# Another order of norm, rank masks and first places around a front's last tile

### Which function is being tuned?

```python
h = tok(x)                                  # 8 images x 64 patches, 768 -> 192
h = h + attn(layernorm(h))                  # 12 heads, rotary, causal
# ffn on xt = layernorm(h), 512 tokens:
scores = softmax(xt @ gate_w.T)             # 32 experts
topk_w, topk_idx = top_k(scores, 2)
h1 = gelu(xt @ W1[e] + b1[e])               # 192 -> 512
h2 = gelu(h1 @ W2[e] + b2[e])               # 512 -> 512
out = (h2 @ W3[e] + b3[e]) @ Wl[e] + bl[e]  # 512 -> 64 -> 192
h = h + sum over the two experts of topk_w * out
```

### What does the change do?

On VectorE the last tile's residual goes in front of the third tile's norm, the third rank mask in front of the fourth choice, and the first two tiles' places behind that choice. On TensorE the third rank goes in front of the fourth gate. No instruction is added or taken away.

```diff
                 if stage is ln2_b and t == 2:
                     choose(0)
+                    ln2_a(3)
                 if stage is ln2_b and t == 3:
                     ranked(0)
                     choose(1)
-                stage(t)
+                if not (stage is ln2_a and t == 3):
+                    stage(t)
             choose(2)
             ranked(1)
+            ranked(2)
+            choose(3)
             place(0, 2)
-            choose(3)
-            ranked(2)
             ranked(3)
             place(2, 2)
...
             xn2_t(3)
             gather(0, 0)
             gather(0, 1)
+            rank(2)
             gate(3)
-            rank(2)
             gather(1, 0)
             gather(1, 1)
             rank(3)
```

### What does the profiler show before the change?

The page is one execution under the profiler, slowest core; times in us unless marked ns, Lnnn a source line. Parts: engine busy times, 40 slices in busy tenths (PEclk is TensorE's granted clock), DMA queues, the critical chain, the costliest instruction groups (busy, mean ns, idle before and its releaser), DMA issues.

```text
span 200.5 us, 4377 instructions
## 1 busy us (share of the span) xinstructions
PE 188.5 (94%) x1564; PEld 115.2 (57%) x1566; DVE 126.9 (63%) x420; ACT 84.4 (42%) x211; POOL 50.9 (25%) x80
## 2 busy tenths in 40 slices
PE   7689997899999998999999999999999999999990
PEld 7577654578864443466466566565555655544580
DVE  0227798778977655856446445455898964765573
ACT  2203668663528335155254254353363453433120
POOL 8313430013367377783000000000000000002750
PEclk9999999999999999999999999999999999999999
DMA  5899999999412399999999999999999999960222
GB/s 204 286 391 402 436 379 425 402 442 376 143 41 82 86 325 434 398 405 431 400 443 418 417 431 406 432 275 387 412 428 416 421 400 416 434 246 23 61 62 82
DMA packets 19297, 65.65 MB, mean 327 GB/s; under 512 B 2323, under 2 KB 11473, under 8 KB 17102
## 3 DMA queue, kind: packets, MB, share of 16 engines
q1 hardware_dynamic: 17742, 63.22, 80.0%
q0 software_dynamic: 1536, 2.19, 3.5%
HBM read 59.87 MB, written 6.49 MB: 331 GB/s over the span
## 4 chain that ended last, share of the span: by engine, by line
PE 77%; DVE 9%; issue 4%; DMA 4%; SPq 1%; POOL 1%; ACT 0%; DVEq 0%; POOLq 0%
PE bank L1423 28%; PE bank L1408 9%; PE bank L1390 8%; PE bank L1444 6%; PE bank L1398 5%; DMA xp<-in_xp 4%; PE bank L1463 2%; PE bank L1129 2%; PE bank L1518 2%; PE bank L1148 1%; PE bank L1270 1%; PE bank L1315 1%; PE bank L1149 1%; PE bank L1351 1%; PE bank L1504 1%
## 5 line engine op out<-in xcount | busy, mean ns | idle before, releaser
L1423 PE MATMUL bank<-ring,xp 128*64 128x512 f32 x240 | 57.1, 597 | 0.0
L1423 PEld LDWEIGHTS bank<-ring,xp 128*64 128x64 f32 x240 | 24.4, 137 | 18.3 <-issue 10.6
L864 DVE TENSOR_TENSOR xp<-bank,biases 128x512 f32<-128x512 f32 x32 | 22.0, 691 | 15.9 <-PE bank L1408 15.5
L482 POOL DMA_INDIRECT qk_area<-results_d,sl x8 | 8.0, 1006 | 93.9 <-issue 93.9
L956 DVE COPY wt<-bank 64x96 f32<-64x96 f32 x60 | 15.3, 255 | 22.6 <-PE bank L1463 21.7
L596 ACT ACTIVATE xp<-bank 128x512 f32<-128x512 f32 x16 | 9.6, 597 | 33.1 <-PE bank L1423 33.1
L1408 PE MATMUL bank<-cst,xp 128*128 128x128 f32 x128 | 21.0, 286 | 0.5 <-ACT xp L591 0.4
L600 ACT ACTIVATE xp<-xp 128x512 f32<-128x512 f32 x15 | 9.5, 631 | 24.6 <-DVE xp L864 24.6
L1408 PEld LDWEIGHTS bank<-cst,xp 128*128 128x128 f32 x128 | 13.4, 140 | 10.1 <-issue 7.3
L1390 PE MATMUL bank<-ring,wt 128*64 128x256 f32 x128 | 17.3, 392 | 0.2 <-DVE xt L859 0.2
L1129 PE MATMUL bank<-wt,xp 128*128 128x192 f32 x48 | 8.9, 335 | 2.8 <-DMA xp<-in_xp 2.7
(11 more groups left out here) (236 smaller groups left out, 338.9 us busy)
## 6 DMA issues: line engine op xcount, KB each, us to landing
ring<-in_experts SPq DMA_DIRECT2D x16, 2048.0 KB, 16.6
ring<-in_experts SPq DMA_DIRECT2D x16, 768.0 KB, 15.8
ring<-in_experts SPq DMA_DIRECT2D x16, 352.0 KB, 12.5
slots_d<-blank SPq DMA_DIRECT2D x2, 1536.0 KB, 22.8
xp<-in_xp SPq DMA_DIRECT2D x4, 384.0 KB, 7.6
kx<-slots_d SPq DMA_DIRECT2D x15, 96.0 KB, 15.5
results_d<-wt SPq DMA_DIRECT2D x14, 96.0 KB, 11.8
ring<-in_experts SPq DMA_DIRECT2D x1, 1024.0 KB, 17.4
```

What stands on the lines that cost most here:

```text
L864: dve.tensor_tensor(out[:].rearrange("p (k s) -> p k s", s=CAP), bank_[:].rearrange("p (k s) -> p k s", s=CAP), pair_bias(pair, k).to_broa ...
L1423: last = mm(out[q, :], hidden[:, k, q], ring[:, s, c:c + HID], start=k == 0, stop=k == HT - 1)
```

### How fast was the old version?

| | before |
|---|---|
| time of the runs, median | 202.65 us |
| time of the profiled execution | 202.35 us |
| its span | 200.5 us |
| TensorE busy | 188.5 us (94%) |
| VectorE busy | 126.9 us (63%) |
| ScalarE busy | 84.4 us (42%) |
| GpSimd busy | 50.9 us (25%) |
| chain that ended last, TensorE's share | 77% |
| chain that ended last, VectorE's share | 9% |

### What was predicted before the run?

TensorE was taken to set the end: its last 140 us are one nearly gapless chain, so delaying its first expert layer delays the end. 0.6 + 0.2 = 0.8 us more gave 203.5 us, range 202.7 to 204.8.

### What happened to the run time?

Change in run time: +0.55%.

The changed kernel took 204.18 us (median of 20 executions, 202.56 to 207.48), the kernel before 202.83 us (median of 20, 201.75 to 204.51). The ratio is 1.0055, 95% interval 1.003 to 1.008: slower by about 1.1 us. A ratio that stands with an interval leaves out executions that lie over 1.5% above the fastest of their kernel (here those of 206.46 and 207.48 us, two of the six with the lowest TensorE clock), so it can understate a loss that comes in only part of the executions.

The account below looks back on a forecast made before the run.

Parts of the forecast that it names:

- the outcome forecast as likeliest: Whole kernel: time within 0.5% of the kernel before, chance 0.50; slower by over 0.5% had 0.43, faster 0.07.
- The third norm: VectorE, front: last residual goes first, so the norm moves from 49.23 to about 50.0; third choice about 0.2 us late.
- the gate of the last tile: Front: VectorE waits some 0.7 us for the third rank, so this gate, at 53.51 before, comes about 0.9 us later.
- The first expert layer: TensorE, end of the front: net of the new orders, this layer starts about 0.6 us later.
- 0.3 us back: TensorE, front: third mask is ready early, its gather no longer waits for it, which gives back 0.3 us.
- waiting for the third unit's rows: TensorE: SyncE's issue moves from 68.0 to 70.4, a load takes some 2 us, so 0 to 0.5 us is added.
- Weights were said to have slack: SyncE's loads: issue of the next rows and weights shifts by 2.4 us, but weights have slack; no cost given.
- The sum: Whole kernel: 0.6 + 0.2 = 0.8 us more, 203.5 us.
- The step that failed: TensorE, front: transposes, warming products and third gate follow some 0.7 us later; VectorE fills that time with other work.
- The strongest way to a faster kernel: TensorE, front: gathers back to back once third mask is early, third gate not really late; about 0.5 us sooner, 202.1 us.

### Why was the prediction right, and where its reasons were not?

The forecast was 0.8 us more, 203.5 us, between 202.7 and 204.8 us. Measured were 204.18 us and a ratio of 1.0055, so the direction and the range held, though the outcome forecast as likeliest, within 0.5% of the kernel before, was just missed.

The main cause of the measured loss: the last tile's residual ahead of the third norm leaves TensorE idle for 0.81 us, and behind this gap the granted clock falls from full to half in part of the executions. With two warming products put into the gap, and nothing else changed, 0 of 36 executions (of two kernels) had a mean clock of 0.983 or less, against 11 of 32 of the changed kernel and 0 of 71 of the kernel before; the changed kernel's median fell from 205.22 to 203.55 us beside it. A variant with the first places in front, which has the same gap, went from 1.0171 to 1.0003 of the time before with the same two products. What is left with the gap filled is 1.0026 and 1.0006 of the time before in two sets, that is 0.1 to 0.5 us of the measured 1.1 us. Averages over all executions say the same: 204.49 us for the changed kernel (32), 203.52 us for its filled form (24), 203.12 us for the kernel before (71), so about 1.0 of 1.4 us went with the gap. And where the mean clock was 0.995 or more, the changed kernel averaged 203.13 us (10 executions) and the kernel before 202.78 us (53): at full clock its order costs about 0.4 us, with the caution that these executions are picked afterwards. Not shown: a trace of the changed kernel itself with the fall behind this gap. Both of its profiled executions had the gap and kept the clock there; the fall was seen in the trace of a kernel in which only the residual was moved (0.78, 0.50 and 0.87 in three stretches of 2 us) and of the variant with the first places in front (0.50 for 8 us and more). The intervals of the changed kernel's ratio and of its filled form's overlap as well; it is the clocks and the variant that separate.

Point by point, measured from TensorE's last output projection on:

- The third norm was to come about 0.8 us later and VectorE's third choice about 0.2 us later. They came 0.80 and 0.20 us later.
- With the third rank mask ahead of the fourth choice, the gate of the last tile was to come about 0.9 us later, with VectorE waiting some 0.7 us for the third rank. It came 0.81 us later, and the wait was 0.57 us.
- The first expert layer was to start about 0.6 us later. It was 0.45 us: 10.90 us behind the projection, against 10.45 us. The third mask's move alone added 0.07 us and left the time at 1.0015 of the time before (0.9979 to 1.0052), so that was the cheap part. Its gather had waited 0.20 us before and no longer waits, where the prediction gave 0.3 us back for this.
- With the first two tiles' places late, GpSimd's scatters and SyncE's issue of the next rows were to shift by 2.4 us, and to add 0 to 0.5 us of waiting for the third unit's rows. GpSimd got its ranks 2.35 us later and SyncE issued 2.34 us later. Neither trace of the changed kernel had such a wait. It is there all the same in others: 0.55 us in one of the two traces of the filled form, and 0.57 us where GpSimd alone was delayed and the front left on time, which took 1.0042 of the time before, interval 1.0007 to 1.0077. So this term was right in kind, and its size changes from one execution to the next.
- Weights were said to have slack, and no product waited for weights. But the later restart runs on to the end. In the first profiled execution 3.31 us passed from the last store's issue to the first gather of results, 2.63 us before, and VectorE waited 0.21 us more ahead of the last gathered rows. The sum had no term for it. The second trace of the changed kernel (2.62 us) and that of the kernel with GpSimd delayed alone (2.63 us) do not show it, so it is not in every execution.
- The step that failed is a term that the sum did not have: TensorE's clock. The prediction had the transposes behind the norm some 0.7 us later in TensorE's fixed list, and so the gap was in its hands; it priced the gap as the time that VectorE filled with other work, and took the products behind it at full clock. The runs showed a fall of the clock behind it in part of the executions, by the filled kernel's two ratios the largest term (1.1 us less 0.1 to 0.5 us, that is 0.6 to 1.0 us). That the forecast of 0.8 us came near the measured 1.1 us is luck in part: the front's order was put too high by 0.15 us and the wait for rows by up to 0.2 us, and these made up for some of the clock's share.
- The strongest way to a faster kernel was that TensorE's gathers run back to back and the third gate is not really late. It did not come about: the third gate was late by the whole move of the norm.

TensorE's granted clock has two levels in these rows, full (2.4 GHz) and 0.50 of it (1.2 GHz). The Trainium skill, in "TensorE: Matmul & The Clock Gate", section "Part 1: The HAM clock gate (the "warmup" mystery)", says that the throttled state is the default and that activity releases it. The rows agree as far as they go: 0.50 behind an idle gap, 1.00 again while products run on, and no such fall in three traces with products in that gap.

### What carries over to other kernels?

When an order of work is changed, look at what the engine that sets the end is left without, and not only at when the last item arrives: behind a gap of 0.81 us on TensorE, 1.7 us were lost to the half clock in one trace, and in another the stretch to the first expert layer was 4.2 us longer than at full clock. It came only in some executions, so that one trace at full clock proves nothing. Compare the mean granted clock of all executions before explaining a difference by waits. Warming products that fit into a gap that can't be closed are a cheap test and may be a cheap cure; the better cure here is not to put a residual ahead of a norm whose product TensorE waits for.

### What was not expected of the hardware?

- The same gap of 0.81 us was followed by no fall (both traces of the kernel after), by a fall of about 1.7 us of lost clock (only the residual moved; 0.22, 0.50 and 0.13 of three 2 us stretches) and by one of some 10 us at half (first places in front as well, about 52.8 to 63.1 us, so some 5 us of lost clock), though TensorE was busy throughout it (2.00 of each 2 us from 54 us on). What decides between them stays open; six executions are few for the claim that the places in front make it worse.
- The early front shows a fall of its own, about 1.7 us of lost clock between 10 and 44 us, in two of the ten traces. Both had TensorE waiting long for input patches just ahead of it (2.81 us in the changed kernel's second trace, 2.89 us in the variant with the first places in front). Two other traces had such waits and no fall (2.73 us in the changed kernel's first, 3.12 us with GpSimd alone delayed), and in the other six the wait was 1.08 to 1.78 us. This wait lies ahead of everything that the change moves. A mean clock that fits one such fall occurs in 18 of 71 executions of the kernel before.
- Where the clock is half, the same four warming products take 1.65 us instead of 0.92 us.
